# Every third expert block of a mixture-of-experts kernel transposed by DMA instead of TensorE

**Trace summary.** How to read it: one execution, slowest core, us unless ns; L and a number is a source line. 1 busy time by engine, 2 the same in 40 slices (tenths; PEclk the granted TensorE clock), 3 DMA queues, 4 the chain that set the end, 5 groups by cost and what they waited for, 6 DMA issues and landing times.

```text
span 689.5 us, 11082 instructions
## 1 busy us (share of the span) xinstructions
PE 671.3 (97%) x3551; PEld 547.0 (79%) x3551; DVE 307.7 (45%) x551; ACT 289.5 (42%) x421; POOL 282.6 (41%) x253
## 2 busy tenths in 40 slices
PE   6999999999999999999999999999999999999993
PEld 5667777888887888888888888888888888888883
DVE  5886688877985562460642610551533420000000
ACT  7875544455743343333334343434333333434330
POOL 2023122135661365363635444463535363534331
PEclk9999999999999999999999999999999999999997
DMA  8992735497552579594784855694875854322223
GB/s 350 407 397 65 279 118 189 165 323 259 188 202 85 184 196 257 163 245 123 203 254 97 251 150 115 171 241 109 236 221 112 257 113 95 53 44 43 49 35 57
DMA packets 34900, 122.39 MB, mean 177 GB/s; under 512 B 5024, under 2 KB 5024, under 8 KB 34848
## 3 DMA queue, kind: packets, MB, share of 16 engines
q1 hardware_dynamic: 23472, 84.46, 33.7%
q0 software_dynamic: 11376, 37.23, 26.4%
HBM read 87.59 MB, written 37.75 MB: 182 GB/s over the span
## 4 chain that ended last, share of the span: by engine, by line
PE 96%; DMA 1%; ACT 1%; issue 0%; SPq 0%; POOLq 0%; DVE 0%; ACTq 0%
PE psO L449 83%; PE psT L739 5%; PE psT L449 2%; PE psT L482 2%; PE psO L482 1%; PE psG L555 1%; DMA xb<-data_t 1%; PE psS L536 1%; PE psT L523 0%; PE psT L567 0%; POOLq L50 0%; PE psT L544 0%; DVE w_stage L1318 0%; SPq L347 0%; ACT xT L829 0%
## 5 line engine op out<-in xcount | busy, mean ns | idle before, releaser
L449 PE MATMUL psO<-slots,xT 128*128 (+1 forms) x1872 | 435.9, 392 | 0.0
L449 PEld LDWEIGHTS psO<-slots,xT 128*128 128x128 f32 x1872 | 348.2, 188 | 70.6
L1056 ACT ACTIVATE xb<-psO 128x512 f32<-128x512 f32 x78 | 46.7, 599 | 254.5 <-PE psO L449 254.5
L449 PE MATMUL psO<-wT,xT 128*128 128x512 f32 x624 | 152.3, 397 | 0.8 <-ACT psO L887 0.8
L1645 POOL DMA_INDIRECT rows_out<-xb,tok_of x36 | 61.4, 1704 | 212.1 <-ACT xb L1056 211.8
L1306 DVE CAST slots<-raw 128x1024 fp32r<-128x1024 f32 x56 | 49.7, 887 | 191.0 <-PE psO L449 108.8
L449 PEld LDWEIGHTS psO<-wT,xT 128*128 128x128 f32 x624 | 114.3, 188 | 25.9 <-issue 2.7
L1639 POOL TENSOR_TENSOR xT<-x2T,xT 128x1024 fp32r<-128x1024 f32 x38 | 98.0, 2579 | 18.0 <-ACT x2T L1035 17.8
L1308 DVE TENSOR_TENSOR slots<-raw,slots 128x1024 fp32r<-128x1024 f32 x56 | 81.3, 1452 | 1.9
L996 ACT ACTIVATE psO<-bias_slot 128x512 f32 (+1 forms) x78 | 47.0, 602 | 35.6 <-ACT xb L1056 19.6
L1030 ACT ACTIVATE xT<-psT 128x1024 fp32r<-128x1024 f32 x38 | 38.4, 1011 | 7.5 <-PE psT L739 7.5
(11 more groups left out here) (227 smaller groups left out, 507.5 us busy)
## 6 DMA issues: line engine op xcount, KB each, us to landing
raw<-L_ffn_W_e SPq DMA_DIRECT2D x56, 512.0 KB, 5.1
x_rows<-x SPq DMA_DIRECT2D x16, 512.0 KB, 4.6
xb<-data_t SPq DMA_DIRECT2D x12, 512.0 KB, 4.3
mask_stage<-mask_blocks SPq DMA_DIRECT2D x8, 512.0 KB, 10.5
w_stage<-weight_t SPq DMA_DIRECT2D x8, 512.0 KB, 11.2
row_stage<-L_attn_weight SPq DMA_DIRECT2D x8, 512.0 KB, 12.2
xr<-L_attn_data SPq DMA_DIRECT2D x8, 512.0 KB, 5.7
rows_out<-xr SPq DMA_DIRECT2D x8, 512.0 KB, 3.0
```

The source lines that it names most:

```text
L449: last = eng.matmul(psum, xT[:, p, a, kt, :], moving(b, kt), start=(i == 0 and kt == 0 and not seeded), stop=(i == len(PASSES) - 1 and kt ...
L1056: eng.activation(xb[:, b % 2, n * HALF:(n + 1) * HALF], psO[:, n, :], ACT.Relu, scale=1.0 / TOP_K).then_inc(c_out, 1)
```

**Old kernel.**

| what | value |
|---|---|
| median of three runs (lowest, highest) | 691.96 us (690.99, 693.58) |
| the profiled execution: its time, its span | 691.73 us, 689.5 us |
| TensorE matmuls busy | 671.3 us (97%) |
| VectorE, ScalarE, GpSimd busy | 307.7, 289.5, 282.6 us |
| the chain that ended last | TensorE 96% |
| granted TensorE clock, mean over the span | 0.994 |

**Computes.**

```python
def _L0_attn_ref(data, weight, mask):
    ...
    out = jnp.einsum('bsk,nk->bsn', data, w_masked)
    return out

def _L0_ffn_ref(x, W_gate, b_gate, W_e, b_e):
    logits = x @ W_gate + b_gate
    _, top_idx = jax.lax.top_k(logits, TOP_K)
    y_all = jax.nn.relu(jnp.einsum('bsd,edh->bseh', x, W_e) + b_e)
    y = jnp.take_along_axis(y_all, top_idx[..., None], axis=2)
    return y.mean(axis=2)
x = L0_attn_data
x = x + _L0_attn_ref(_layernorm(x, axis=-1), ...)
x = x + _L0_ffn_ref(_layernorm(x, axis=-1), ...)
```

**Patch.** Sixteen tiles are now also stored as two 16-bit planes (`x2_planes`): ScalarE separates the halves of each 32-bit value, and a second store writes them. From block 5 on, every third block (5, 8, ..., 38) is gathered from the planes into its own buffer, transposed by a DMA that ScalarE issues after the first half of the third block before it, and put together by ScalarE into `x2T` and `xT`. The other blocks share three gather buffers in place of four. VectorE's weight split waits at every second chunk for one more half block, and a load of a pair of chunks waits for the transpose that was issued by then. Four small tables for these waits are computed by VectorE. In the last rounds of the first stage the copies for block 0 come later in the order.

```diff
+        x2_planes = nc.dram_tensor("x2_planes", (N_TOK, 2 * D), U16, kind="Internal").ap()
+        planes = [at("planes_even", [P, 2, D], U16, raw_offset), at("planes_odd", [P, 2, D], U16, bias_offset + H * 4)]
+        turned = at("turned", [P, 2 * KT, P], U16, xr_offset + D * 4)
...
-            return (rows_a[:, cols], rows_b[:, cols], x2[:, 0, cols], x2[:, 1, cols])[b % 4]
+            ring = 3 if by_dma(b) else turns_of_pe(b) % 3
+            return (rows_a[:, cols], rows_b[:, cols], x2[:, 0, cols], x2[:, 1, cols])[ring]
...
+        def by_dma(b):
+            return b > EARLY + 2 and b % 3 == 2
...
+            def store_planes(t):
+                eng.wait_ge(c_planes, t + 1)
+                eng.dma_start(x2_planes[t * P:(t + 1) * P, :], planes[t % 2][:].rearrange("p h d -> p (h d)")).then_inc(l_planes[t % 2], 16)
...
+                    if kt % 2 == 0 and n > KT:
+                        pair = n // 2 - 1
+                        if n == KT + 2:
+                            eng.wait_ge(c_pace, KT // 2 + 4)
+                        turned_by = after_turn[0:1, pair % (KT // 2), pair // (KT // 2) - 1:pair // (KT // 2)]
+                        eng.wait_ge(l_turn, eng.value_load(turned_by, min_val=16, max_val=16 * (N_TURNS + 1)))
                     eng.dma_start(raw[:, kt % 2, :], w_rows(expert, kt)).then_inc(l_raw[kt % 2], 16)
...
-                if b > EARLY and b + 1 < N_BLOCKS:
+                if b > EARLY and b + 1 < N_BLOCKS and not by_dma(b + 1):
                     transpose_rows(b + 1)
...
-                eng.wait_ge(c_rhi, 2 * b - 1)
+                eng.wait_ge(c_rhi, 2 * b if by_dma(b) else 2 * b - 1)
...
+            def split_planes(t):
+                eng.wait_ge(c_ln2, t + 1)
+                ...
+                eng.activation(planes[t % 2][:], x2[:, t % 2, :].bitcast(U16).rearrange("p (d h) -> p h d", h=2), ACT.Copy).then_inc(c_planes, 1)
...
                 if i + 1 < NB:
                     stats1(i + 1)
                     seed_mean(i + 1, 0)
+                if i < NB:
+                    split_planes(i - 1)
...
+            def turn_rows(b):
+                eng.wait_ge(l_gather[3], 16 * turns_of_dma(b))
+                ...
+                eng.dma_start_transpose(turned[:], rows_of(b).bitcast(U16)).then_inc(l_turn, 16)
+
+            def join_rows(b):
+                eng.wait_ge(l_turn, 16 * (turns_of_dma(b) + 1))
+                eng.wait_ge(c_rlo, b - 1)
+                eng.activation(x2T[:].bitcast(U16).rearrange("p k (t h) -> p h (k t)", h=2),
+                               turned[:].rearrange("p (h k) t -> p h (k t)", h=2), ACT.Copy).then_inc(c_rhi, 1)
+                eng.wait_ge(c_rhi, 2 * b - 1)
+                eng.wait_ge(c_half, NH * b)
+                eng.activation(xT[:, b % 2, HI, :, :], x2T[:], ACT.Copy).then_inc(c_rhi, 1)
...
+                if b + 1 < N_BLOCKS and by_dma(b + 1):
+                    join_rows(b + 1)
                 if b >= 2:
                     eng.wait_ge(l_add[b % 2], 16 * (b // 2))
                 for n in range(NH):
                     eng.wait_ge(c_half, NH * (b + 1) + n + 1)
                     eng.activation(xb[:, b % 2, n * HALF:(n + 1) * HALF], psO[:, n, :], ACT.Relu,
                                    scale=1.0 / TOP_K).then_inc(c_out, 1)
+                    if n == 0 and b + 3 < N_BLOCKS and by_dma(b + 3):
+                        turn_rows(b + 3)
...
             for e in range(2, N_EXP):
-
-                used = eng.value_load(through[0:1, e - 2:e - 1], min_val=NH, max_val=NH * (N_BLOCKS + 1))
-                eng.wait_ge(c_half, used)
                 for kt in range(KT):
+                    if kt % 2 == 0:
+                        when = pace[0:1, kt // 2, e - 2:e - 1]
+                        used = eng.value_load(when, min_val=NH, max_val=NH * (N_BLOCKS + 1))
+                        eng.wait_ge(c_half, used)
                     ...
                     split_chunk(e, kt)
```

More of the change, by code:

```diff
@@ L10 @@
 I32 = mybir.dt.int32
+U16 = mybir.dt.uint16
 ALU = mybir.AluOpType
@@ L78, in build @@
         wT = at("wT", [P, 2, KT, D], F32R, slot_base + slot_bytes)
+        raw_offset = cursor[0]
         raw = sb("raw", [P, 2, H], F32)
+        bias_offset = cursor[0]
+        planes = [at("planes_even", [P, 2, D], U16, raw_offset), at("planes_odd", [P, 2, D], U16, bias_offset + H * 4)]
         bias_slot = sb("bias_slot", [P, 2, H], F32)
@@ L198, in build @@
         through = sb("through", [P, N_EXP], I32)
+        pace = sb("pace", [P, KT // 2, N_EXP - 1], I32)
+        turn_part = sb("turn_part", [P, KT // 2, N_EXP - 1], I32)
+        turn_no = sb("turn_no", [P, KT // 2, N_EXP - 1], I32)
+        after_turn = sb("after_turn", [P, KT // 2, N_EXP - 1], I32)
         tok_half = sb("tok_half", [P, NH], I32)
-        assert cursor[0] <= xr_offset + 2 * D * 4 and end <= nc.sbuf_usable_end
+        assert cursor[0] <= xr_offset + D * 4 and end <= nc.sbuf_usable_end
+        turned = at("turned", [P, 2 * KT, P], U16, xr_offset + D * 4)
         def rows_of(b, cols=slice(0, D)):
-            return (rows_a[:, cols], rows_b[:, cols], x2[:, 0, cols], x2[:, 1, cols])[b % 4]
+            ring = 3 if by_dma(b) else turns_of_pe(b) % 3
+            return (rows_a[:, cols], rows_b[:, cols], x2[:, 0, cols], x2[:, 1, cols])[ring]
         def resid(t, cols=slice(0, D)):
@@ L294, in build @@
         c_first, c_pick = sem("c_first"), sem("c_pick")
+        c_pace = sem("c_pace")
+        c_planes, c_clear, l_turn = sem("c_planes"), sem("c_clear"), sem("l_turn")
+        l_planes = even_odd("l_planes")
         c_tok_half = sem("c_tok_half")
@@ L299, in build, with turns_of_pe, turns_of_dma @@
         FIRST_KNOWN, FIRST_TOK = 4, 15
-        HI0_AT = {10: (0,), 11: (1, 2), 12: (3, 4), 13: (5, 6), 14: (7,)}
+        HI0_AT = {10: (0,), 11: (1, 2), 12: (3,), 13: (4, 5), 14: (6,), 15: (7,)}
         GATHER_AT = NB - 2
+        def by_dma(b):
+            return b > EARLY + 2 and b % 3 == 2
+        def turns_of_pe(b):
+            return len([c for c in range(1, b + 1) if not by_dma(c)])
+        def turns_of_dma(b):
+            return len([c for c in range(1, b + 1) if by_dma(c)])
+        N_TURNS = turns_of_dma(N_BLOCKS - 1)
+        assert [b for b in range(N_BLOCKS) if by_dma(b)] == list(range(5, 5 + 3 * N_TURNS, 3))
         def turn_bank(b):
@@ L392, in _ @@
             load_x(7)
-            for t in (1, 2):
-                store_x1(t)
-                store_x2(t)
+            store_planes(0)
+            store_x1(1)
+            store_x2(1)
+            store_planes(1)
+            store_x1(2)
+            store_x2(2)
             def expert_of(place):
@@ L409, in _ @@
                     load_rows(i + 1)
+                store_planes(i - 2)
                 store_x1(i - 1)
@@ L420, in _ @@
                 store_x2(i - 1)
-            eng.wait_ge(s_spare, 16)
+            store_planes(NB - 1)
+            for p in range(2):
+                eng.wait_ge(l_planes[p], 16 * (NB // 2))
             eng.wait_ge(c_sown, NH * (NB - FIRST))
@@ L728, in transpose_rows @@
             def transpose_rows(b):
-                eng.wait_ge(l_gather[b % 4], 16 * (b // 4 + 1))
+                eng.wait_ge(l_gather[turns_of_pe(b) % 3], 16 * (turns_of_pe(b) // 3 + 1))
                 if b == 0:
@@ L894, in gate_out @@
                 eng.activation(gated[:], psG[:, 0:P], ACT.Copy).then_inc(c_gated, 1)
+            def split_planes(t):
+                eng.wait_ge(c_ln2, t + 1)
+                if t == 0:
+                    eng.wait_ge(s_spare, 16)
+                elif t == 1:
+                    eng.wait_ge(c_sums, NH)
+                else:
+                    eng.wait_ge(l_planes[t % 2], 16 * (t // 2))
+                eng.activation(planes[t % 2][:], x2[:, t % 2, :].bitcast(U16).rearrange("p (d h) -> p h d", h=2), ACT.Copy).then_inc(c_planes, 1)
             def norm2(t):
@@ L898, in norm2 @@
                     eng.wait_ge(l_x2[t % 2], 16 * (t // 2))
+                    eng.wait_ge(c_planes, t - 1)
                 eng.wait_ge(c_rs2, RS2 * (t + 1))
@@ L949, in _ @@
             square1(5)
+            norm2(0)
+            split_planes(0)
             gate_out(0)
-            norm2(0)
             seed_mean(4, 0)
@@ L958, in _ @@
             mean1(6)
+            split_planes(1)
             gate_out(3)
@@ L962, in _ @@
             norm2(2)
+            split_planes(2)
             gate_out(4)
@@ L965, in _ @@
             x_hi(6)
+            split_planes(3)
             seed_mean(5, 1)
@@ L969, in _ @@
             seed_mean(6, 0)
+            split_planes(4)
             x_hi(7)
@@ L976, in _ @@
             seed_mean(7, 0)
+            split_planes(5)
             x_hi(8)
@@ L983, in _ @@
             seed_mean(8, 0)
+            split_planes(6)
             def seed_half(b, slot, n):
@@ L998, in _ @@
             for i in range(LOOP, NB + 1):
-                if i + 1 <= NB:
+                if i + 1 < NB:
                     x_hi(i + 1)
```

(70 more changed lines are left out.)

**After the run.** Faster: a run takes 1.2% less time than it did.

The changed kernel takes 683.78 us (median of six runs, 682.02 to 688.61) against 692.06 us before in the same session: ratio 0.9883, 95% interval 0.9849 to 0.9917. The profiled execution took 682.73 us with a span of 681.0 us; its granted clock averaged 0.996. The page of the kernel after: its span, the busy time of the engines, and the chain that ended last.

A forecast was written before the change was run, and what follows sets the result against it. TensorE was taken to bound the kernel in the expert stage: 691.96 us - 9.5 for twelve blocks' transposes + 2.5 for the first stage and the passage = 685 us, with 680 to 693 us in 8 of 10 cases.

The forecast's parts named there:

- The price of a transpose: Expert stage: a block's eight transposes hold up its 48 matmuls by 0.79 us; twelve blocks without them save 9.5 us.
- The charge of 2.5 us for the first stage and the passage: 2 us for ScalarE's splits delaying seeds of the accumulator in the first stage, 0.5 us for the passage between stages.
- what is added lies beside the path: Expert stage: DMA transposes (needed about 17 us after issue), joining copies, weight split and subtraction fit beside TensorE's work.
- The joining copies: Expert stage: copies joining the planes take an estimated 3 us, against 1.01 and 1.02 us for the old pair.
- The weights had room: VectorE waited 16.68 us for TensorE after one expert's chunks, more than one transpose (4 to 6 us) takes from weights.
- The other side, a transpose of 25 us: Expert stage: slowed DMA transposes make 12 blocks lose about 3 us each, giving 721 us; slower by over 0.5%: 0.15.
- two limits, about 17 us and under 22: DMA transpose: needed about 17 us after issue; the slow case was 25 us instead of under 22.

The follow-up runs named there:

- without the gate: Changed kernel with weight loads no longer waiting for a transpose to land, all else kept: 682.43 us, ratio 0.986 to the kernel before.

**Why the prediction was right in the time and wrong in three of its terms.**

The main cause of the faster time is what the prediction named: TensorE bounds the expert stage, and twelve blocks lost their eight transposes there. With these transposes put back as dead work the kernel took 692.83 us, no faster than before (ratio 1.0022); with no block turned by DMA and all else kept it took 690.9 us. The forecast was 685 us, the time 683.78. That it came so near is in part luck: of three errors in the sum two made it too slow, by 0.9 and 3.1 us, and one too fast, by 2.4.

- **The price of a transpose was a little low.** The prediction took the gap of 0.79 us between a block's transposes and its matmuls, 9.5 us in all. A pair of blocks with one set of transposes took 22.66 us, with two sets 23.55 to 23.59, so one set costs 0.89 to 0.93. The expert stage without stalls was 10.38 us shorter than before: the term was 0.9 us too small. The difference stands in the matmuls, which join into one run: 96 of them go from their start to the next transposes in 21.87 us, where two runs of 48 took 21.97.
- **The charge of 2.5 us for the first stage and the passage failed.** The splits have the size that was estimated (1.90 us each against "some 2"), but no split came ahead of a seed that TensorE waited for: TensorE waited for nothing from 30 to 219 us, with ScalarE at 37.40 of 50 us from 150 to 200. The later place of the copies for block 0 even removed a wait of 0.80 us, so that the expert stage began 0.56 us earlier. With all of the change but the DMA transposes, the kernel was 0.7 us faster than before (ratio 0.9991, 0.9981 to 1.0).
- **The statement that what is added lies beside the path missed the issue.** The joining copies fit as forecast (2.52 + 1.06 us, estimated 3) and never waited for a transpose. But the prediction counted no time for issuing the transpose. The issue and what hangs on it put 3.3 to 5.3 us between ScalarE's relu and a seed that TensorE needs within half a block (some 5.5 us); with the issue behind the seed it was under 1 us. For three of the twelve issues the seed came too late (the first of them also lost 0.95 us because ScalarE waited for the gather from the planes). With the issue moved behind the seed the three stalls were gone and the kernel took 680.1 us; the stalls cost 2.38 us between the two profiled executions.
- **The weights had room, as forecast.** VectorE still waited 99.3 us for TensorE in six waits (108.8 before). With the weight loads no longer held for the transpose the kernel took 682.43 us, within the interval of the change, and the slowest of the transposes landed in 13.2 us.
- **The other side, a transpose of 25 us, did not come near.** With the weight loads free to run beside the transposes the latest landing was 13.2 us, 3 us or more inside the 16 to 19 us from an issue to the joining copy. (The prediction set two limits, about 17 us and under 22, and did not say where the second came from.) Had the prediction looked at ScalarE's queue and not at the landing, it would have found the place where the change really loses.

The account of the profiled pair: 10.38 us less in the expert stage, 2.38 us of it lost to late seeds, 0.56 us from the earlier start, together 8.56 us; the spans differ by 8.5 (689.5 - 681.0).

**What to carry to other kernels.**

Moving work from the bounding engine to a DMA is worth the stretch of that engine's timeline that closes up, which is read best from block to block. What it costs is first the issue, here 2.38 us of TensorE's time: an engine that issues a DMA and also feeds the bounding engine should issue right after it has delivered what is waited for, not right before. And a transfer with a deadline needs its landing time compared with the distance to its first reader before a gate is built around it.

**What the runs showed of the hardware.**

- Issuing a transpose by DMA is slow. The record of the issue on ScalarE lasted 1.37 to 4.43 us (median 2.76) in the changed kernel and up to 5.88 with the dead transposes put back, where SyncE's issue of a plain transfer of the same 512 KB has a median of 0.33 us. From the end of the record to the seed behind it another 1.3 to 2.4 us passed, in which ScalarE loaded two table entries; why these were slow stays open. A transposed transfer moves in 2,080 packets (24,960 for twelve), for 0.52 MB each.
- The time of the issue varies, and so does the kernel's: six runs of the change spread over 6.6 us (682.02 to 688.61), five with the issue behind the seed over 0.31 us (680.05 to 680.36). That the first makes the second fits, but is not shown, as the slowest run of the change was not profiled.
- A late seed can cost more than its wait: with the dead transposes put back, TensorE stood 1.87 us for a seed, its granted clock then fell from 1.00 to 0.50 (1.2 GHz) for some microseconds, and the next 48 matmuls took 12.78 us instead of 11.16.
- The transposes landed 4.2 us after their issue at best; the median was 5.0 us with the issue behind the seed and 6.9 without the gate. The Trainium skill, "DMA: Bandwidth & Descriptors", section "Latency and other measured facts", gives 261 GB/s for a DMA transpose with a non-contiguous middle dimension; for 524,288 bytes that would be 2.0 us, by an estimate from this page. The trace has twice that and more, landing included, and the measurement decides.
- Weight loads beside a transpose did no measurable harm to the time: with no load held for a transpose the kernel took 682.43 us, against 683.78 with the hold (ratios to the kernel before 0.986 and 0.9883). The Trainium skill, "DMA: Bandwidth & Descriptors", section "Rules for kernel authors", says, where it tells which transposes have to be kept apart so that they don't corrupt each other, that one next to ordinary transfers needs nothing. In this kernel nothing was needed for the time either.
